# Reordering the beginning of a two-layer cross-attention kernel

## The chip, the cores and the metric

The kernel runs on one core of a Trainium2 chip. The metric is the device time of one execution in microseconds; the figure of a kernel is the median of its runs.

## The reference

x has 4 batches of 256 tokens and 512 columns, the context 4 batches of 64 tokens. The program has four parts, each added to x. The change touches the first, and K and V of the third:

```python
xn = layernorm(x)                                   # over 512 columns
q  = (xn @ Wq0)                                     # 32 heads of 128
kv = concatenate([context, xn], axis=1)             # 64 + 256 = 320 keys a batch
k, v = kv @ Wk0, kv @ Wv0                           # 4 KV heads, each for 8 query heads
x = x + softmax(q @ k.T / sqrt(128)) @ v @ Wo0
x = x + base_and_lora_experts(layernorm(x))
k1, v1 = split(context @ Wkv1 + bkv1)               # third part: 8 KV heads, context alone
x = x + cross_attention(layernorm(x), k1, v1, Wq1, bq1, Wo1, bo1)
x = x + gated_ffn(layernorm(x))
```

## The kernel before

Every product of two float32 matrices is made of three matmuls: both operands are split into a rounded high part and the rest (hi and lo), and hi*hi, lo*hi and hi*lo are summed in PSUM. The high part is a copy on ScalarE, the low part a subtraction, on VectorE in this beginning and on POOL for the weights of attention.

**The beginning** computes all K and V of both attention parts and puts them into DRAM scratch (`kscr0`, `vscr0`, `kscr1`, `vscr1`), from where attention loads them back by group. It is a list of `kv_blocks`, made by weight `chunks` of 256 columns (512 KB each, three buffers `kvw_raw` and, split, `kvw`). Kinds of block: `kx` is K of one head for 512 tokens of x, `kc` K of one head for the 256 context tokens, `vx` V of two heads for 128 tokens of x, `vc` the same for 128 tokens of context, `vT` V of the third part. `kx` is 12 matmuls of 512 columns, all others 12 of 256. The order before: chunk 0 gives two `kc` for the third part; chunk 1, at `n == NX`, gives `kx`, `kc`, `kx` for a first head, then for a second; and so on to 48 blocks. LayerNorm of x (`ln_stats`, `ln_std`, `ln_apply`, the transposes `ln_T`, `ln_hi`, `ln_lo`) stands between chunk 0 and chunk 1.

A block passes through four PSUM banks (`psKV`), two value buffers (`kv_val`) and four staging buffers (`stage`): TensorE sums (`kv_sum`), ScalarE writes the value (`kv_value`, L769 or L772) and then its high copy (L776), VectorE its low part (L1019, `kv_split`), SyncE stores both (`store(n)`, L402 on). TensorE may sum block n when the value of block n - 4 is out; ScalarE may copy block n into staging when the store of block n - 4 has landed (`kv_stored`). `stage` lies over `Q`, `kvw` over `PT`, `kvw_raw` over `prob`, so attention may write these only when the blocks are done.

Each engine's order is written out by hand, with counting semaphores between them. SyncE issues every DMA: the loads of context, x and chunks, the stores, the constants at the start of chunk 4 (`const_loads`), and behind the last stores `first_loads`, with the first Wo, K and V. For the key bias of the third part, TensorE makes a small product per `kc` three blocks later (`bias_group`).

**Attention** of the first part runs 64 steps (16 pairs of heads by 4 batches), software-pipelined: step t makes the Q projection for t, the scores for t - 2, the transposes for t - 3, the product with V for t - 4 and Wo for t - 6. The first steps are unrolled (`known`). Its first scores need Q's copy and low part (L832, L1124), and that copy waits for all stores.

## Time and profile before

| what | value |
|---|---|
| median of 3 runs | 1417.84 us (1417.35 to 1418.2) |
| profiled execution | 1415.03 us, span 1413.2 us |
| TensorE busy in the span | 1349.9 us (96%) |
| first matmul | 8.98 us |
| first scores of attention | 128.81 us |

The span runs from the first to the last instruction of the profiled execution. Times in the timeline are from its start. A busy TensorE is not TensorE at its peak: at half clock the same matmuls take longer.

### The profile page before, as it was taken

How to read it: one execution, taken by the hardware profiler on the slowest of the kernel's cores; microseconds unless marked ns; L12 is line 12 of the kernel's file. 1: busy time of each engine (PE TensorE's matmuls, PEld its weight loads, DVE VectorE, ACT ScalarE, POOL GpSimd, SP SyncE). 2: the span in 40 equal slices, each digit the busy share in tenths (PEclk: the TensorE clock that was granted, in tenths of full speed). 3: DMA queues.
4: the chain of work that ended last, by engine and by line, in shares of the span. 5: the costliest groups of instructions: out<-in, count | busy, mean ns of one | idle time of the engine just before them, and what ended most of it. 6: DMA issues, size and time to landing. Idle time of an engine off the chain costs nothing.

```text
span 1413.2 us, 25272 instructions
## 1 busy us (share of the span) xinstructions
PE 1349.9 (96%) x7464; PEld 1176.5 (83%) x7464; DVE 872.0 (62%) x1834; ACT 707.7 (50%) x1926; POOL 512.1 (36%) x801
## 2 busy tenths in 40 slices
PE   5997999999999999999999897999999988999998
PEld 4896888888888888888888686899999976888886
DVE  6443666666666666666666768777777786334333
ACT  4544554554545445445445324777667664333332
POOL 0012644455445455454444305555555410001001
PEclk8999999999999999999999999999999999999999
DMA  5686100220002200021000103222223012232331
GB/s 178 210 241 202 38 23 16 67 67 26 26 22 56 62 30 30 32 82 35 15 15 1 60 16 99 80 68 75 73 78 108 19 45 83 96 105 90 96 105 67
DMA packets 82405, 100.21 MB, mean 71 GB/s; under 512 B 15857, under 2 KB 50737, under 8 KB 82225
## 3 DMA queue, kind: packets, MB, share of 16 engines
q1 hardware_dynamic: 82352, 99.57, 22.8%
q8 instruction: 26, 0.43, 0.1%
q14 instruction: 27, 0.21, 0.0%
HBM read 82.70 MB, written 16.84 MB: 70 GB/s over the span
## 4 chain that ended last, share of the span: by engine, by line
PE 88%; DVE 4%; SPq 2%; DMA 2%; ACT 2%; issue 1%; POOL 0%; POOLq 0%; ACTq 0%; DVEq 0%
PE bank L1383 26%; PE bank L1385 26%; PE bank L1384 26%; PE bank L1486 6%; DMA vscr<-arena 2%; PE bank L1516 1%; PE bank L1517 1%; PE bank L1633 1%; DVE xnT_lo L1058 1%; DVE xn L1051 1%; PE bank L1420 1%; SPq L423 1%; DVE xres L1307 1%; PE bank L1626 0%; DVE bn L1037 0%
## 5 line engine op out<-in xcount | busy, mean ns | idle before, releaser
L1383 PE MATMUL bank<-arena 128*128 128x320 f32 (+2 forms) x952 | 344.9, 362 | 12.9 <-DVE arena L1124 6.3
L1385 PE MATMUL bank<-arena 128*128 128x320 f32 (+2 forms) x952 | 339.2, 356 | 0.0
L1384 PE MATMUL bank<-arena 128*128 128x320 f32 (+2 forms) x952 | 338.3, 355 | 0.0
L1117 DVE TENSOR_REDUCE negmax<-bank 128x1 f32<-128x320 f32 x256 | 125.8, 491 | 218.3 <-PE bank L1385 218.2
L843 ACT ACTIVATE arena<-bank 128x384 fp32r<-128x384 f32 x256 | 126.1, 493 | 240.6 <-PE bank L1486 240.3
L1383 PEld LDWEIGHTS bank<-arena 128*128 128x128 f32 x952 | 180.5, 190 | 47.8 <-issue 14.3
L1383 PE MATMUL bank<-xnT_hi,arena 128*128 128x512 f32 x512 | 212.1, 414 | 7.6 <-DVE xnT_lo L1058 6.1
L1384 PEld LDWEIGHTS bank<-arena 128*128 128x128 f32 x952 | 180.8, 190 | 32.2
L1385 PE MATMUL bank<-xnT_lo,arena 128*128 128x512 f32 x512 | 202.1, 395 | 0.0
L1384 PE MATMUL bank<-xnT_hi,arena 128*128 128x512 f32 x512 | 201.9, 394 | 0.0
L1385 PEld LDWEIGHTS bank<-arena 128*128 128x128 f32 x952 | 180.5, 190 | 23.5
L664 POOL TENSOR_SCALAR prob<-prob,rinv 128x64 f32<-128x64 f32 x256 | 81.9, 320 | 286.7 <-DVE rinv L1144 286.7
L1136 DVE TENSOR_TENSOR arena<-bank,arena 128x384 fp32r<-128x384 f32 x256 | 140.9, 551 | 24.3 <-ACT arena L843 24.3
L668 POOL TENSOR_SCALAR prob<-prob,rinv 128x320 f32<-128x320 f32 x256 | 137.5, 537 | 42.5 <-POOL prob L664 42.5
L849 ACT ACTIVATE prob<-bank,negmax 128x320 f32<-128x320 f32 x256 | 134.0, 524 | 5.8 <-DVE negmax L1117 5.8
L1486 PE MATMUL bank<-ident,prob 128*128 128x128 f32 x768 | 125.0, 271 | 0.0
L1383 PE MATMUL bank<-arena,xnT_hi 128*128 128x256 f32 (+1 forms) x384 | 114.5, 298 | 8.8 <-ACT prob L914 5.1
L1383 PEld LDWEIGHTS bank<-xnT_hi,arena 128*128 128x128 f32 x512 | 97.1, 190 | 24.2 <-issue 3.9
L1385 PEld LDWEIGHTS bank<-xnT_lo,arena 128*128 128x128 f32 x512 | 97.0, 189 | 21.1
L1385 PE MATMUL bank<-arena,xnT_hi 128*128 128x256 f32 (+1 forms) x384 | 113.7, 296 | 0.0
L1384 PE MATMUL bank<-arena,xnT_lo 128*128 128x256 f32 (+1 forms) x384 | 113.7, 296 | 0.0
L1384 PEld LDWEIGHTS bank<-xnT_hi,arena 128*128 128x128 f32 x512 | 97.5, 190 | 15.9
(142 smaller groups left out, 2441.0 us busy)
## 6 DMA issues: line engine op xcount, KB each, us to landing
wo_raw<-wo SPq DMA_DIRECT2D x24, 512.0 KB, 3.5
wq_raw<-wq SPq DMA_DIRECT2D x32, 256.0 KB, 2.6
wq_raw<-wq1T SPq DMA_DIRECT2D x32, 256.0 KB, 2.7
prob<-gateT SPq DMA_DIRECT2D x28, 256.0 KB, 3.0
prob<-upT SPq DMA_DIRECT2D x28, 256.0 KB, 3.5
wo_raw<-downT SPq DMA_DIRECT2D x28, 256.0 KB, 2.6
vscr<-arena SPq DMA_DIRECT2D x48, 128.0 KB, 2.1
arena<-kscr SPq DMA_DIRECT2D x16, 320.0 KB, 3.6
```

The source lines that it names most:

```text
L423: sp.dma_start(vscr0[h:h + 2, 0:S2, z, 2 * part + half, KT - 1, :].rearrange("h p d -> p h d"), st[S2 * half:S2 * half + S2, z].rearrange( ...
L664: pool.tensor_scalar(prob[:, r, keys:keys + S2], prob[:, r, keys - S2:keys], rinv[:, r, 0:1], 1.0, ALU.mult, ALU.mult).then_inc(a.norm, 1)
L668: pool.tensor_scalar(prob[:, r, 0:keys], prob[:, r, 0:keys], rinv[:, r, 0:1], 1.0, ALU.mult, ALU.mult).then_inc(a.norm, 1)
L843: act.activation(PT[:, 0, (k - 3) % 2, 0:nkt, u * P:(u + 1) * P], psT[u % 2][:, 0:nkt * P].rearrange("p (t q) -> p t q", t=nkt), ACT.Copy) ...
L849: act.activation(prob[:, r, 0:keys], psS[u % 2][:, 0:keys], ACT.Exp, bias=negmax[:, r, 0:1], accum_out=rowsum[:, r, 0:1]).then_inc(a.exp, 1)
L1051: dve.tensor_scalar(xn[:, tt % 4, :], xres[:, tt, :], mv[:, tt, 0:1], rstd[:, tt:tt + 1], ALU.subtract, ALU.mult).then_inc(ln_xn, 1)
L1117: dve.tensor_reduce(negmax[:, r, 0:1], psS[u % 2][:, 0:keys], AX, ALU.max, negate=True).then_inc(a.negmax, 1)
L1136: dve.tensor_tensor(PT[:, 1, (k - 3) % 2, 0:nkt, cols], psT[u % 2][:, 0:nkt * P].rearrange("p (t q) -> p t q", t=nkt), PT[:, 0, (k - 3) % ...
L1383: pe.matmul(dst, wT[0], mv_[0], start=first, stop=False)
L1384: pe.matmul(dst, wT[1], mv_[0], start=False, stop=False)
L1385: return pe.matmul(dst, wT[0], mv_[1], start=False, stop=last)
L1486: last = pe.transpose(psT[u % 2][:, kt * P:(kt + 1) * P], prob[:, r, kt * P:(kt + 1) * P], ident[:])
```

## The change

- The context and the first chunk are loaded and split in two halves each (`head`), in turn; chunk 1 is loaded ahead of x's second part.
- The blocks are reordered: within a chunk of K the `kc` of both heads come first; the `kc` of chunks 0, 1 and 2 come ahead of the first `kx`, those of chunk 3 between chunk 1's two pairs of `kx`. LayerNorm's steps are spread over these blocks.
- The low parts of chunks 1 to 3 are made by POOL.
- The scratch is laid out anew (K's context part apart, V by pairs of heads) so that a store is one DMA (`vc` two instead of eight). K's load becomes two DMAs, V's stays three with shorter runs.
- The first Wo is loaded with the constants, and K and V for the first group at the start of chunk 7 (block 30), ahead of that chunk's later stores, once the blocks of chunks 0 to 5 are stored.
- The last eight blocks use a second staging buffer `stage1`; the last four (`LATE`) are computed inside attention's steps 0 to 3, in two banks. Q's copy waits for the stores of the first 40 blocks alone.
- SyncE's loop over groups is written out.

```diff
         PT = carve(2, 2, KT, 512)
+        stage1 = carve(2, 4, CW)
...
-        kscr0 = nc.dram_tensor("kscr0", (KV0, P, 2, B, KEYS), F32).ap()
-        vscr0 = nc.dram_tensor("vscr0", (KV0, P, 2, B, KT, HD), F32).ap()
+        kscr0 = nc.dram_tensor("kscr0", (KV0, P, 2, B, L), F32).ap()
+        kcscr0 = nc.dram_tensor("kcscr0", (KV0, P, 2, B, S2), F32).ap()
+        vscr0 = nc.dram_tensor("vscr0", (KV0 // 2, P, B, TPB, 2, 2, HD), F32).ap()
+        vcscr0 = nc.dram_tensor("vcscr0", (KV0 // 2, S2, B, 2, 2, HD), F32).ap()
...
-                parts = [("kx", 0, 512), ("kc", 0, B * S2), ("kx", 1, 512)] if y == 0 else [("kc", 0, B * S2)]
-                return [(k, h + j, n, w) for j in range(2) for k, n, w in parts]
+                parts = [("kc", 0, B * S2), ("kx", 0, 512), ("kx", 1, 512)] if y == 0 else [("kc", 0, B * S2)]
+                return [(k, h + j, n, w) for k, n, w in parts for j in range(2)]
...
+        kv_blocks = (kv_blocks[0:4] + kv_blocks[8:10] + kv_blocks[4:6] + kv_blocks[10:12] + kv_blocks[6:8]
+                     + kv_blocks[12:])
+        NB = len(kv_blocks)
         N0 = sum(len(blocks(c)) for c in range(8))
+
+        def head(n):
+
+            d = 2 * (n // 2)
+            if n % 2:
+                cols = slice(d * CW, (d + 2) * CW)
+                return kvw[:, :, 0, cols], kvw_raw[:, 0, cols], (kvw_src[0][:, cols])
+            return None, cT[:, d:d + 2, :], ctxT[:, d:d + 2, :]
...
+        split_after = {4: 12, 5: 13, 6: 16, 7: 18, 8: 28, 9: 30, 10: 40, 11: 42}
+        LATE = NB - 4
+
+        def kv_bank(n):
+
+            return psKV[2 + n % 2] if n >= LATE else psKV[n % 4]
+
+        def staged(n, w):
+
+            return stage1[:, :, n % 4, 0:w] if n >= N0 else stage[:, :, n % 4, 0:w]
...
+            for n in range(4):
+                sp.dma_start(head(n)[1], head(n)[2]).then_inc(head_in[n], 16)
             sp.dma_start(bkv_sb[:], bkv).then_inc(b1_in, 16)
+            x_load(0)
             sp.dma_start(bq_sb[:], bq).then_inc(b1_in, 16)
-            x_load(0)
+            chunk_in(1)
             x_load(1)
-            chunk_in(1)
+            chunk_in(2)
             x_load(2)
             x_load(3)
-            chunk_in(2)
             chunk_in(3)
...
                 elif kind == "vx":
-                    for z in range(2):
-                        sp.dma_start(vscr0[h:h + 2, :, z, part // TPB, part % TPB, :].rearrange("h p d -> p h d"),
-                                     st[:, z].rearrange("p (h d) -> p h d", h=2)).then_inc(done, 16)
+                    sp.dma_start(vscr0[h // 2, :, part // TPB, part % TPB].rearrange("p z h d -> p z (h d)"),
+                                 st).then_inc(done, 16)
                 else:
                     for half in range(2):
-                        for z in range(2):
-                            sp.dma_start(
-                                vscr0[h:h + 2, 0:S2, z, 2 * part + half, KT - 1, :].rearrange("h p d -> p h d"),
-                                st[S2 * half:S2 * half + S2, z].rearrange("p (h d) -> p h d", h=2)).then_inc(done, 16)
+                        sp.dma_start(vcscr0[h // 2, :, 2 * part + half].rearrange("p z h d -> p z (h d)"),
+                                     st[S2 * half:S2 * half + S2]).then_inc(done, 16)
...
-                sp.dma_start(K[:, :, b, :].bitcast(F32), kscr0[g, :, :, b, :]).then_inc(a.k_in[b], 16)
-
-            def load_v(g, b):
+                sp.dma_start(K[:, :, b, 0:L].bitcast(F32), kscr0[g, :, :, b, :]).then_inc(a.k_in[b], 16)
+                sp.dma_start(K[:, :, b, L:KEYS].bitcast(F32), kcscr0[g, :, :, b, :]).then_inc(a.k_in[b], 16)
+
+            def load_v(hp, hh, b):
+
+                g = 2 * hp + hh
                 wait(sp, a.pv, B * (PPG * g - 1) + b + 1 if not isinstance(g, int) or g else 0)
-                sp.dma_start(V[:, :, b, 0:KT - 1, :].bitcast(F32), vscr0[g, :, :, b, 0:KT - 1, :]).then_inc(a.v_in[b], 16)
+                sp.dma_start(V[:, b, 0:KT - 1].rearrange("p t z d -> p (t z) d").bitcast(F32),
+                             vscr0[hp, :, b, :, :, hh, :].rearrange("p t z d -> p (t z) d")).then_inc(a.v_in[b], 16)
                 for z in range(2):
-                    sp.dma_start(V[S2 * z:S2 * z + S2, 0, b, KT - 1, :].bitcast(F32),
-                                 vscr0[g, 0:S2, z, b, KT - 1, :]).then_inc(a.v_in[b], 16)
-
-            def group(g, last):
+                    sp.dma_start(V[S2 * z:S2 * z + S2, b, KT - 1, 0, :].bitcast(F32),
+                                 vcscr0[hp, :, b, z, hh, :]).then_inc(a.v_in[b], 16)
...
+            for n in range(NB):
                 c = starts(n)
-                if c == 1:
-                    chunk_in(4)
-                if c is not None and 1 <= c < len(chunks) - 4:
-                    chunk_in(c + 4)
+                if c is not None and 1 <= c < len(chunks) - 3:
+                    chunk_in(c + 3)
                 if c == 4:
                     const_loads()
+                    load_wo(0)
                 store(n)
-                if n >= N0 + 2 and n % 2:
-                    first_loads((n - N0 - 2) // 2)
+                if c == 7:
+                    for r in range(4):
+                        sp.wait_ge(kv_stored[r], stored(blocks_through(5), r))
+                    for b in range(B):
+                        load_k(0, b)
+                        load_v(0, 0, b)
...
+            for c in range(1, 4):
+                pool.wait_ge(kvw_hi, c)
+                pool.tensor_tensor(kvw[:, 1, c % 3, :], kvw_raw[:, c % 3, :], kvw[:, 0, c % 3, :],
+                                   ALU.subtract).then_inc(kvw_split, 1)
...
+            for n in range(LATE):
+                if n == 0:
+                    split_chunk(1)
                     ln_std(0, 0)
+                if n == 2:
+                    ln_hi(0, 0)
                     ln_std(0, 1)
-                    ln_hi(0, 0)
-                    split_chunk(1)
+                    split_chunk(2)
+                if n == 3:
+                    act.wait_ge(b1_in, 32)
+                    act.activation(bqs[:, 0, :], bq_sb[:], ACT.Copy).then_inc(bq_hi, 1)
+                    act.wait_ge(ones_done, 2)
+                    act.activation(ones_r[:], ones[:], ACT.Copy).then_inc(ones_done, 1)
+                if n == 4:
                     ln_hi(0, 1)
+                    split_chunk(3)
+                if n == 5:
                     ln_std(0, 2)
                     ln_std(0, 3)
-                    split_chunk(2)
                 block_out(n)
-                if n in (NX, NX + 1):
-                    ln_hi(0, n - NX + 2)
-                if starts(n) is not None and 1 <= starts(n) < len(chunks) - 2:
-                    split_chunk(starts(n) + 2)
+                if n in (6, 7):
+                    ln_hi(0, n - 4)
+                for c in range(4, 12):
+                    if split_after[c] == n:
+                        split_chunk(c)
...
-                                    act.wait_ge(kv_stored[n], stored(len(kv_blocks), n))
+                                    act.wait_ge(kv_stored[n], stored(N0, n))
                             act.activation(dst, psQ[kq % 2][:], ACT.Copy).then_inc(a.q_hi, 1)
+                            if known and t < 2:
+                                block_out(LATE + t)
...
+                            if known and s == 0 and u == 0:
+                                act.wait_ge(kvw_split, len(chunks) - 1)
...
+            ln_stats(0, 0)
+            ln_apply(0, 0)
+            for n in range(LATE):
                 if n == 1:
-                    ln_stats(0, 0)
-                if n == NX:
-                    ln_apply(0, 0)
                     ln_stats(0, 1)
                     ln_apply(0, 1)
+                if n == 2:
                     ln_lo(0, 0)
-                    split_chunk(1)
+                if n == 3:
+                    dve.wait_ge(bq_hi, 1)
+                    dve.tensor_tensor(bqs[:, 1, :], bq_sb[:], bqs[:, 0, :], ALU.subtract).then_inc(bq_split, 1)
+                if n == 4:
                     ln_lo(0, 1)
                     ln_stats(0, 2)
+                    ln_stats(0, 3)
...
-                    pe.wait_ge(kv_value, n - 3)
+                    pe.wait_ge(kv_value, n - 1 if n >= LATE else n - 3)
                 if kind == "kx":
                     pe.wait_ge(ln_lo_done, 4 * part + 4)
                 for d in range(DT):
+                    if n == 0 and d % 2 == 0:
+                        pe.wait_ge(head_split, d + 2)
...
+            def late_block(n):
+
+                if n % 2 == 0:
+                    pe.wait_ge(kvw_split, kv_blocks[n][0])
+                kv_block(n)
+
+            for n in range(LATE):
+                if n == 2:
                     ln_T(0, 0)
+                if n == 4:
                     ln_T(0, 1)
-                if starts(n) is not None:
-                    pe.wait_ge(kvw_split, starts(n) + 1)
+                if starts(n):
+                    pe.wait_ge(kvw_split, starts(n))
                 kv_block(n)
-                if n in (NX, NX + 1):
-                    ln_T(0, n - NX + 2)
+                if n in (6, 7):
+                    ln_T(0, n - 4)
...
+                        if known and (t < 2 and u == 3 or t in (2, 3) and u == 1):
+                            late_block(LATE + t)
...
-            pe.wait_ge(kv_value, len(kv_blocks))
             attention()
```

## Rows read from the trace of the kernel before

**Rows 1.** The page: the span, and the chain's shares by engine.
```profile
span 1413.2 us, 25272 instructions
...
PE 88%; DVE 4%; SPq 2%; DMA 2%; ACT 2%; issue 1%; POOL 0%; POOLq 0%; ACTq 0%; DVEq 0%
```

**Rows 2.** TensorE timeline: two projection blocks; start, us, engine, line, operation.
```profile
42.82 0.28 PE L1383 MATMUL bank<-cT_hi,arena 128*128 128x256 f32 x1
...
44.26 0.40 PE L1383 MATMUL bank<-xnT_hi,arena 128*128 128x512 f32 x1
...
47.00 0.28 PE L1383 MATMUL bank<-cT_hi,arena 128*128 128x256 f32 x1
```

**Rows 3.** TensorE timeline, first 37 us and first scores; idle and releaser in brackets.
```profile
8.98 0.55 PE L1383 MATMUL bank<-cT_hi,arena 128*128 128x256 f32 x1 [8.98 <-DVE arena L1012]
...
17.75 1.97 PE L1420 MATMUL bank<-ident,xn 128*128 128x128 f32 x8 [3.40 <-DVE xn L1051]
...
25.32 0.76 PE L1383 MATMUL bank<-xnT_hi,arena 128*128 128x512 f32 x1 [1.50 <-DVE xnT_lo L1058]
...
36.94 0.47 PE L1383 MATMUL bank<-xnT_hi,arena 128*128 128x512 f32 x1 [1.74 <-DVE xnT_lo L1058]
...
117.57 0.50 PE L1383 MATMUL bank<-xnT_hi,arena 128*128 128x512 f32 x1 [1.50 <-ACT kv_val L769]
...
128.81 0.61 PE L1383 MATMUL bank<-arena 128*128 128x320 f32 x1 [5.49 <-DVE arena L1124]
```

**Rows 4.** Windows: busy time by engine, granted clock (1.00 full), DMA share, GB/s.
```profile
core 0: us, PE busy (x) PEld busy (x) DVE busy (x) ACT busy (x) POOL busy (x), PEclk, DMA share, GB/s
...
17.00:18.00 1.00, 0.25 (x1) 0.25 (x2) 0.96 (x3) 0.00 (x0) 0.00 (x0) 0.75 0.43 144
...
31.00:32.00 1.00, 1.00 (x10) 1.00 (x10) 1.00 (x2) 0.97 (x3) 0.00 (x0) 0.92 0.00 0
...
132.00:134.00 2.00, 2.00 (x10) 1.86 (x9) 0.60 (x3) 0.13 (x1) 0.00 (x0) 0.61 0.92 261
```

**Rows 5.** ScalarE timeline: first split, a block's value, table load, copies behind stores.
```profile
4.43 1.06 ACT L744 ACTIVATE cT_hi<-xn 128x1024 fp32r<-128x1024 f32 x1 [2.40 <-DMA xn<-ctxT]
...
11.92 0.48 ACT L769 ACTIVATE kv_val<-bank,bks 128x256 f32<-128x256 f32 x1 [4.34 <-PE bank L1385]
...
15.33 1.28 ACT L783 ACT_TABLE_LOAD   x1
...
64.60 0.60 ACT L772 ACTIVATE kv_val<-bank 128x512 f32<-128x512 f32 x1 [1.91 <-PE bank L1385]
...
77.48 0.42 ACT L776 ACTIVATE arena<-kv_val 128x256 fp32r<-128x256 f32 x1 [4.96 <-DMA kscr<-arena]
...
127.34 1.08 ACT L832 ACTIVATE arena<-bank 128x512 fp32r<-128x512 f32 x2 [9.22 <-DMA vscr<-arena]
```

**Rows 6.** SyncE timeline: DMA issues (x8, x1, x2) of stores and first loads.
```profile
85.90 6.07 SPq L423 DMA_DIRECT2D vscr<-arena  x8
...
116.85 0.63 SPq L442 DMA_DIRECT2D arena<-kscr  x1
...
120.39 1.26 SPq L448 DMA_DIRECT2D arena<-vscr  x2
```

**Rows 7.** DMA view of the first 40 us: GB/s in each us.
```profile
GB/s 0 16 188 418 407 326 383 399 412 397 404 410 406 414 332 94 118 144 0 0 0 0 0 0 139 381 4 0 0 0 0 0 0 111 287 352 351 208 35 0
```

**Rows 8.** VectorE timeline: LayerNorm of two tiles, statistics and scaling.
```profile
13.22 1.28 DVE L1037 BATCH_NORM_STATS2 bn<-xres 128x6 f32<-128x512 f32 x2
...
17.15 1.00 DVE L1051 TENSOR_SCALAR xn<-xres,mv,rstd 128x512 f32<-128x512 f32 x2
```

**Rows 9.** POOL timeline: its subtractions of 512 and of 1024 columns.
```profile
79.07 1.29 POOL L638 TENSOR_TENSOR arena<-wq_raw,arena 128x512 fp32r<-128x512 f32 x1
...
121.02 2.40 POOL L647 TENSOR_TENSOR arena<-wo_raw,arena 128x1024 fp32r<-128x1024 f32 x1
```

**Rows 10.** VectorE timeline, one subtraction; its line's min, median and longest, ns.
```profile
79.21 1.44 DVE L1019 TENSOR_TENSOR arena<-kv_val,arena 128x256 fp32r<-128x256 f32 x1
...
L1019 DVE TENSOR_TENSOR arena<-kv_val,arena x48: 403/426/1436, 12.9 to 118.1; 128x256 fp32r<-128x256 f32 x40, 128x512 fp32r<-128x512 f32 x8
```

More of the change, by code:

```diff
@@ L353, in starts @@
             c = kv_blocks[n][0]
-            return c if n == 0 or kv_blocks[n - 1][0] != c else None
-        def ends(n):
-            c = kv_blocks[n][0]
-            return c if n + 1 == len(kv_blocks) or kv_blocks[n + 1][0] != c else None
+            return c if c not in [blk[0] for blk in kv_blocks[:n]] else None
         def blocks_through(c):
-            return sum(len(blocks(k)) for k in range(c + 1))
+            return 1 + max(n for n, blk in enumerate(kv_blocks) if blk[0] == c)
+        split_after = {4: 12, 5: 13, 6: 16, 7: 18, 8: 28, 9: 30, 10: 40, 11: 42}
[4 more added lines that the diff above has]
+            return stage1[:, :, n % 4, 0:w] if n >= N0 else stage[:, :, n % 4, 0:w]
         block = ctx.enter_context(nc.Block())
@@ L512, in _ @@
                 load_wo(dp + 1)
[L513 to L515 removed]
+            group(0, 1, False)
+            group(1, 0, False)
+            group(1, 1, True)
             sp.wait_ge(a0.T, UNITS * STEPS)
```

134 lines of the change are left out of this document (61 added, 73 removed).

## The prediction

> **What bounds the kernel now.** The page gives a span of 1413.2 us inside an execution of 1415.03 us, and its chain of waits lies 88% on TensorE [rows 1]. So the kernel is worth what TensorE does not lose, and the change touches the stretch in which it loses: everything before the first scores. I read the TensorE timeline from its start to those scores, then looked up who releases each gap.
>
> First the work without loss. At full speed a projection block of 256 columns takes 1.44 us (42.82 to 44.26) and one of 512 takes 2.74 (44.26 to 47.00) [rows 2]. Before the first scores (128.81 us) TensorE does 40 blocks of 256 (57.6 us), 8 of 512 (21.9), eight products for the key bias of three matmuls of 256 (a quarter block, 0.36 each: 2.9), the transposes of x (four pairs of tiles; 1.97 us a pair at half clock, so about 1.0: 4.0) and two Q projections (5.5): 91.9 us. So 36.9 us are lost, and 2.2 behind that: the first scores come after 5.49 idle, and the clock is back only at about 133.3 (the window 132 to 134 shows 0.61), 4.5 us at half speed [rows 2, 4].
>
> Where they go: at 36.94 us 11.4 us of work are done (three blocks of 256, one of 512, four pairs of transposes, one bias product), so 25.5 are lost there. The first matmul waits until 8.98 for the whole context and the whole first weight chunk to land and be split in two; then TensorE runs out of context blocks and sits through LayerNorm (3.40, then more gaps before 25.32), at half clock: granted 0.75 of full in the window 17 to 18 and full again only from 31 [rows 3, 4]. The record says full speed before 17, but that is not how it ran: 24 matmuls of 256 from 8.98 to 14.35 (17.75 less 3.40) are 0.22 us apiece against 0.12 later. From 36.94 to the scores another 11.4 go: 5.49 idle at the end, 1.50 just before, and some 4.4 in small stops. Their releaser is a store: ScalarE waits 9.22 us for stores of V before it may write Q over the staging buffers [rows 5], and SyncE needs 6.07 us to issue the eight DMAs of a block of V's context [rows 6]. Lost in all 25.5 + 11.4 + 2.2 = 39.1.
>
> **The change, part by part.** *Halves and order of the first loads.* The DMA record runs at about 400 GB/s from 3 us on; summed, 0.26 MB have passed at 3.15, 0.52 at 3.75, 1.05 at 5.05, 1.57 at 6.5, 2.1 at 7.9 [rows 7]. The 512 KB context is taken up at 4.43 [rows 5], 0.65 after its bytes pass. So the four halves land at 3.8, 4.4, 5.05 and 5.7, x's first part at 7.1, chunk 1 at 8.6. A half costs ScalarE 0.55 (half of 1.06) and VectorE about 0.65 (its 128x512 operations take 0.64 [rows 8]): TensorE starts at 5.8 instead of 8.98, gets its second half at 7.1, and ends the first two blocks at 11.0.
>
> *LayerNorm earlier, all context blocks first.* ScalarE now splits chunk 1 (8.6 to 9.65), loads the table for the square root (1.28) and has std at 11.2; VectorE scales two tiles (1.00) [rows 5, 8], TensorE transposes from 12.0 to 14.0, and the second pair of context blocks follows at once. From 12.0 it has work without a gap of LayerNorm's making, so I let the clock rise at 17.5; before, 5.7 us of closely spaced matmuls came ahead of the rise (25.32 to 31) [rows 3, 4]. The third pair of context blocks covers LayerNorm of tiles 2 and 3, and the first blocks on x follow.
>
> *Chunks 1 to 3 subtracted on POOL.* A 128x1024 subtraction there is 2.40 us [rows 9]. On POOL these three stand ahead of Wq, which lands only after block 16, so nobody waits behind them. They do not lie on TensorE's path (chunk 2: 16.1 to 18.5, wanted at 20), but may on VectorE's: beside a POOL subtraction of 1.29 that began at 79.07, VectorE's subtraction of 79.21, whose sort takes 0.43, took 1.44 and ended 0.29 behind POOL's [rows 9, 10]. VectorE is due for such a one (block 1) 0.1 us after POOL starts on chunk 2. I let it wait for POOL's end: 2.4 us on VectorE, through which the bias's second half comes at 20.7 when TensorE wants it at 18.5: 2.2 us lost. If POOL is second, nothing is. The Trainium skill (SBUF — State Buffer, "SBUF: two separate sides") states that a VectorE operation with two SBUF inputs and a GpSimd operation exclude each other for the whole instruction; the trace agrees with its 1.44. By the rule the loss is the 2.2 of my sum; by the row's delay taken as it stands (1.0) it would be about 0.8.
>
> Carried on so, the first four blocks on x and all transposes end at 33.1, with six blocks of 256, two of 512, four pairs and three bias products done: 19.2 of work, 13.9 lost instead of 25.5.
>
> *One DMA per store.* SyncE issues one where it issued two, and two for a context block of V instead of eight. The small stops of 4.4 and the 1.50 (5.9) have this queue behind them; I leave 1.0 of them.
>
> *Constants and the first Wo at chunk 4.* Before, block 15 was ready at 64.4 (taken up at 64.60) and the copy of block 20, which waits for block 16's store, ran only at 77.48, 4.96 idle [rows 5]: 13.1 later, just as TensorE came to block 25 (nine blocks and two bias products, 13.7). The load of Wo, 512 KB or 1.3 us at 400 GB/s, now goes ahead of that store; with POOL's 2.40 on Wo beside VectorE's work I take 1.5 lost (0 to 4).
>
> *K and V for the first group at block 30.* Twenty DMAs stand in SyncE's queue ahead of block 31's store, 0.63 us each as those of before (0.63 and 1.26 for two [rows 6]): 12.4 us. Block 30's store is out 2.0 us after the block (value 0.48, copy 0.42, subtraction 0.43, waits, the issue itself), so block 31's comes at 14.4 and lands some 3 later, at 17.4. ScalarE's copy of block 35 needs that buffer, and TensorE's block 40 needs block 36's value, behind that copy: 18.4. TensorE gets there 9 blocks and two bias products after block 30, 13.7. So it stands 4.7 us. That is longer than the 3.2 us after which the clock had fallen at 17.5 [rows 3, 4], so 2.2 more as at the scores. If the stores get through in time the cost is 0; at 0.9 us an issue it is 12.5.
>
> *Four blocks inside attention.* They are 5.8 us of TensorE either way; the 0.9 that each costs ScalarE and the 0.43 of VectorE lie beside its own 1.44 [rows 2, 5, 10]. Q no longer waits for all stores, only for those of the first 40 blocks, since the last eight have a buffer of their own; K, V and Wo are there. So 5.49 and the 2.2 of half clock go. Chunk 11 is loaded late by SyncE's delay (lands at about 26.4 after block 30, split 27.4); Q's copy is due at 28.7, so it is covered; without that cover each us late shows in full.
>
> *In attention*, K comes in two DMAs and V in runs of 512 bytes; four per group of sixteen steps, on a queue that is idle there: nothing.
>
> **The sum.** After: 13.9 + 1.0 + 1.5 + 4.7 + 2.2 = 23.3 lost, against 39.1: 15.8 less. 1415.03 - 15.8 = 1399.2 for an execution like the profiled one. The runs shown have a median of 1417.84, 2.8 above it; 15.8 off that is **1402.0**, the forecast.
>
> **Rivals.** *The stores hold.* The K and V issues overlap or ScalarE has more room, TensorE never stands at block 40: 6.9 better, 1395.1. For it: eight to nine blocks of room; against: twenty times 0.63.
>
> *The clock stays low through the beginning.* If the gaps left (1.0 before 12.0, 2.2 at 18.5, others) keep TensorE at half speed until the first blocks on x are done, the 12.6 us of work between 17.5 and 33.1 take twice as long, less 3.0 of waiting that they hide: 9.6 worse, 1411.6. For it: from 17.5 to 31 that is what happened before; against: the gaps were 1.5 to 3.4 then. The Trainium skill (TensorE: Matmul & The Clock Gate, "HAM oscillation") describes bursts between waits that run at the low clock again and again; the trace agrees for 17.5 to 31.
>
> *Issues cost more.* V's loads now have four runs a partition instead of two. At 0.9 us each TensorE stands 10.3: 5.6 worse, 1407.6.
>
> *Slower.* The same block of twenty DMAs decides it alone: each 0.05 us more per issue costs 1.0, so at 1.41 the 15.8 are gone, and at 1.55 the kernel is 2.8 slower, 1420.6. Below 0.40 each there is no stall at all; no DMA among these rows costs over 0.76 (6.07 for eight), so I give this little.
>
> **How the numbers follow.** Forecast 0.47 (its own range 1398 to 1406), stores hold 0.2, dear issues 0.13, low clock 0.1, slower 0.05, the rest 0.05 close to no change. The range 1393.5 to 1411 takes in the first three and part of the fourth. A change of 0.2% (2.8 us) is about what can be told from none: faster 0.91, within 0.04, slower 0.05.
>
> **What would show it.** First matmul near 5.8; first block on x near 25 and the second closed near 33; VectorE's subtraction of block 1 near 2.4 us long or its neighbour POOL late; a gap of 4 to 5 us in TensorE near the first of the last eight blocks, with ScalarE waiting for a store; no gap before the first scores, which come near 111. Wrong if that gap is absent or twice as long, or if the granted clock is 0.50 beyond 20 us.

## The result, and the profile after

The changed kernel takes **1413.36 us** (median of 8 runs, 1409.78 to 1415.18) where the kernel before takes 1418.51 (8 runs, 1415.98 to 1419.93): a ratio of 0.9962 [0.995, 0.9974]. It is 5.2 us faster, where 15.8 were forecast, and lies 2.4 us above the range. The two profiled spans differ by 2.8 (1413.2 and 1410.4). Executions of one kernel lie up to 3.6 us from their median in these runs and up to 6.7 in those below, and the profiled one of before was a short one (1415.03).

The page of the changed kernel, the lines that answer to [rows 1]:

```profile
span 1410.4 us, 25122 instructions
...
PE 89%; DVE 4%; DMA 2%; ACT 1%; SPq 1%; issue 1%; POOL 0%; POOLq 0%; ACTq 0%; DVEq 0%
```

TensorE's timeline of the changed kernel, against [rows 3]: its stops of over 0.7 us up to 160 us, and the first scores (118.57):

```profile
6.26 0.55 PE L1427 MATMUL bank<-cT_hi,arena 128*128 128x256 f32 x1 [6.26 <-DVE arena L1041]
8.64 0.58 PE L1427 MATMUL bank<-cT_hi,arena 128*128 128x256 f32 x1 [0.76 <-DVE arena L1041]
...
14.14 1.32 PE L1466 MATMUL bank<-ident,xn 128*128 128x128 f32 x8 [1.83 <-DVE xn L1089]
...
22.15 0.37 PE L1427 MATMUL bank<-arena,bqs 128*4 128x256 f32 x1 [2.52 <-DVE bqs L1110]
...
72.00 0.39 PE L1427 MATMUL bank<-arena,xnT_hi 128*128 128x256 f32 x1 [3.05 <-ACT kv_val L792]
...
102.28 0.55 PE L1427 MATMUL bank<-cT_hi,arena 128*128 128x256 f32 x1 [6.25 <-ACT kv_val L792]
...
118.57 0.31 PE L1427 MATMUL bank<-arena 128*128 128x320 f32 x1
...
137.40 0.61 PE L1427 MATMUL bank<-arena 128*128 128x320 f32 x1 [5.41 <-POOL prob L688]
```

The beginning is shorter, and the stop of 5.49 us that stood before the first scores is gone. But there are three stops that the kernel before did not have, at 72, 102 and 137, and each is followed by a stretch at half clock. Windows of the changed kernel, as [rows 4]:

```profile
core 0: us, PE busy (x) PEld busy (x) DVE busy (x) ACT busy (x) POOL busy (x), PEclk, DMA share, GB/s
...
4.00:5.00 1.00, 0.00 (x0) 0.00 (x0) 0.21 (x1) 0.87 (x2) 0.00 (x0) 1.00 0.77 242
...
15.00:16.00 1.00, 1.00 (x7) 1.00 (x6) 1.00 (x3) 0.93 (x2) 0.00 (x0) 0.50 0.91 363
...
23.00:24.00 1.00, 1.00 (x6) 1.00 (x5) 0.81 (x2) 0.16 (x1) 0.00 (x0) 0.50 0.94 314
26.00:27.00 1.00, 1.00 (x10) 0.91 (x10) 1.00 (x3) 0.82 (x3) 0.68 (x1) 1.00 0.83 205
...
75.00:76.00 1.00, 1.00 (x7) 1.00 (x6) 0.61 (x2) 0.60 (x2) 0.00 (x0) 0.50 0.00 0
...
104.00:106.00 2.00, 2.00 (x11) 2.00 (x11) 1.09 (x3) 1.83 (x6) 0.00 (x0) 0.50 0.96 327
...
138.00:140.00 2.00, 2.00 (x9) 1.76 (x8) 0.76 (x2) 0.79 (x2) 0.97 (x3) 0.50 0.11 42
```

At 0.50 a matmul of 256 columns starts 0.21 us after the one before it (75 to 76), at 1.00 it starts 0.12 after it (26 to 27); the number in brackets counts all that overlap the window. The column is no guide ahead of the clock's first fall: it reads 1.00 from the start, but the first matmuls, too, start 0.21 apart, up to 11.4. Taking from each microsecond what the granted clock lacks of 1.00, the half clock costs 1.7 us behind the stop at 72 (0.50 from 73.0 to 76.3), 2.4 behind that at 102 (to 107.0) and 1.9 behind that at 137.

Who releases them is read on ScalarE (its timeline; [rows 5] before):

```profile
4.13 0.63 ACT L768 ACTIVATE cT_hi<-xn 128x512 fp32r<-128x512 f32 x1 [2.10 <-DMA xn<-ctxT]
4.76 0.63 ACT L766 ACTIVATE arena<-prob 128x512 fp32r<-128x512 f32 x1
6.21 0.63 ACT L768 ACTIVATE cT_hi<-xn 128x512 fp32r<-128x512 f32 x1 [0.82 <-DMA xn<-ctxT]
7.23 0.63 ACT L766 ACTIVATE arena<-prob 128x512 fp32r<-128x512 f32 x1 [0.39 <-DMA prob<-wkv]
10.30 1.06 ACT L774 ACTIVATE arena<-prob 128x1024 fp32r<-128x1024 f32 x1 [2.44 <-DMA prob<-wk]
...
71.25 0.42 ACT L796 ACTIVATE arena<-kv_val 128x256 fp32r<-128x256 f32 x1 [6.73 <-DMA kscr<-arena]
...
101.44 0.42 ACT L796 ACTIVATE arena<-kv_val 128x256 fp32r<-128x256 f32 x1 [9.67 <-DMA vscr<-arena]
```

The stops at 72 and 102 are those of the prediction: ScalarE's copy waits for the store that frees its staging buffer. But the two stores are late for different reasons, as SyncE's queue below shows. The one for 102 is issued late: it starts at 98.78, behind the twenty K and V transfers (85.84 to 98.74), and has landed 2.6 us later. The one for 72 is issued at 62.81 and takes 8.4 us to land. Ahead of it stand chunk 7, the constants and Wo, 2.3 MB issued from 57.92 on (Wo itself takes 8.2 us), and the DMA engines are fully busy from 62 to 72 (1.01). The third has another cause. It is seen on SyncE's queue (as [rows 6]; an entry's time over all its DMAs includes the waits between them):

```profile
62.33 0.43 SPq L455 DMA_DIRECT2D wo_raw<-wo  x1
62.81 1.36 SPq L434 DMA_DIRECT2D kscr<-arena  x2
...
85.84 0.59 SPq L460 DMA_DIRECT2D arena<-kscr  x1
...
97.58 1.16 SPq L470 DMA_DIRECT2D arena<-vcscr  x2
98.78 0.59 SPq L438 DMA_DIRECT2D vscr<-arena  x1
...
108.61 22.43 SPq L436 DMA_DIRECT2D vscr<-arena  x8
131.22 0.96 SPq L451 DMA_DIRECT2D wq_raw<-wq  x2
```

and on POOL:

```profile
134.19 0.62 POOL L655 TENSOR_SCALAR arena<-wq_raw 128x512 fp32r<-128x512 f32 x1 [6.08 <-DMA wq_raw<-wq]
134.89 1.26 POOL L658 TENSOR_TENSOR arena<-wq_raw,arena 128x512 fp32r<-128x512 f32 x1
...
136.61 0.53 POOL L688 TENSOR_SCALAR prob<-prob,rinv 128x320 f32<-128x320 f32 x1 [0.17 <-POOL prob L684]
```

The last of the eight stores in the entry at 108.61 are those of the four blocks inside attention. They wait, and Wq of the second pair stands behind them: it is issued at 131.22, POOL splits it from 134.19, POOL's scaling of the probabilities stands behind the split, and TensorE waits for that until 137.40.

By these rows the loss after the change is 16.2 in the beginning (all transposes are done at 35.4, with the 19.2 of work that the prediction counts there), 4.75 at 72 (3.05 + 1.7), 8.65 at 102 (6.25 + 2.4) and 7.3 at 137 (5.4 + 1.9): 36.9, against 39.1 before. That leaves 2.2, and the spans show 2.8. Of the 16.2, the four waits up to 22.15 are 11.4 and the half clock is most of the rest. The first scores confirm the sum: ahead of them stand 89.0 us of work (the 91.9 less two late blocks), which leaves 29.6 lost, as 16.2 + 4.75 + 8.65 do.

### The profile page after: what moved, and what is told of

Read it like the earlier page. It is cut to its first block, busy times and chain, and to the rows that moved or that the text cites. A ratio compares the mean times of both kernels' runs of the same rounds, so it can differ in the third digit from the quotient of the medians.

```text
span 1410.4 us, 25122 instructions
## 1 busy us (share of the span) xinstructions
PE 1349.6 (96%) x7464; PEld 1178.9 (84%) x7464; DVE 871.8 (62%) x1833; ACT 709.9 (50%) x1928; POOL 518.7 (37%) x804
## 4 chain that ended last, share of the span: by engine, by line
PE 89%; DVE 4%; DMA 2%; ACT 1%; SPq 1%; issue 1%; POOL 0%; POOLq 0%; ACTq 0%; DVEq 0%
PE bank L1427 27%; PE bank L1429 26%; PE bank L1428 26%; PE bank L1539 6%; PE bank L1573 1%; PE bank L1574 1%; PE bank L1689 1%; DMA kscr<-arena 1%; DVE xn L1089 1%; DVE xnT_lo L1096 1%; DVE xres L1351 1%; PE bank L1466 1%; PE bank L1682 0%; DMA prob<-wk 0%; DVE arena L1330 0%
## 5 line engine op out<-in xcount | busy, mean ns | idle before, releaser
L1427 PEld LDWEIGHTS bank<-arena 128*128 128x128 f32 x952 | 179.8, 189 | 46.3 <-issue 12.9
```

Source lines behind the costliest of these rows:

```text
L1427: pe.matmul(dst, wT[0], mv_[0], start=first, stop=False)
```

## Experiments

Each experiment is one edit to the changed kernel unless it says otherwise; its ratio, with its interval, is to runs of the kernel before on the same chip. The changed kernel, run again beside the first three, gave 1412.64 us, 0.9968 [0.9956, 0.9979], with the same three stops (2.56, 6.67, 5.36 us). The end of the stretch is marked by SyncE's first load behind the first attention (prob<-wbT): it is issued at 780.37 there, at 780.89 in the first profile and at 784.17 in the kernel before. This mark is in every trace.

**Wq of the second pair ahead of the late stores.**

```diff
+                if n == LATE:
+                    load_wq(1, 0)
+                    load_wq(1, 1)
                 store(n)
...
```

> Changed kernel, but the two Wq loads of the second pair stand in SyncE's queue ahead of the last four stores instead of behind them. Theory of the queue: the gap near 137 comes from these loads, which wait in order behind the stores of blocks computed inside attention; it goes, 5.4 us idle and about 2.0 of half clock behind it, so 7.4 us (0.5%) less than the changed kernel. Rival, the pipeline's own filling: the releaser named is POOL's normalisation, which is late at attention's start whatever Wq does; then the gap keeps 4 us or more and the time stays.

Measured: 1403.99 us, 0.9913 [0.9895, 0.9931], 8.65 below the changed kernel beside it; the mark comes at 771.39, 9.0 earlier. The stop near 137 is gone. SyncE's timeline of this kernel has Wq between the two halves of what was one entry:

```profile
106.90 7.62 SPq L436 DMA_DIRECT2D vscr<-arena  x4
114.57 1.10 SPq L451 DMA_DIRECT2D wq_raw<-wq  x2
115.71 13.21 SPq L436 DMA_DIRECT2D vscr<-arena  x4
```

So the order in this queue is the cause, shown by the edit that does nothing else.

**The twenty K and V transfers spread over blocks 30 to 37.**

```diff
+                if 30 <= n < 38:
+                    if n % 2:
+                        load_v(0, 0, (n - 30) // 2)
+                    else:
+                        load_k(0, (n - 30) // 2)
```

> Changed kernel, but the twenty early DMAs of K and V go two or three behind each of the stores of blocks 30 to 37 instead of all behind block 30's. Theory of the queue: the gap of 6.25 us near 102 is the time in which no store is issued; it goes, with about 2.1 us of half clock, 8.3 us (0.6%) less than the changed kernel. Rival, the transfers: 2.6 MB of K and V fill the DMA engines and the stores land late wherever these are issued; then a gap of 3 us or more stays, or is spread over several.

Measured: 1411.83 us, 0.9956 [0.9942, 0.9969]: 0.8 gained, which is not clear of the noise, and not 8. The long stop became three. TensorE's stops there in this kernel:

```profile
98.87 0.39 PE L1429 MATMUL bank<-cT_hi,arena 128*128 128x256 f32 x1 [0.72 <-ACT kv_val L794]
...
101.63 0.47 PE L1429 MATMUL bank<-xnT_hi,arena 128*128 128x512 f32 x1 [1.07 <-ACT kv_val L791]
...
107.71 0.36 PE L1429 MATMUL bank<-cT_hi,arena 128*128 128x256 f32 x1 [3.08 <-ACT kv_val L791]
```

SyncE is busy without a pause from 87 to 107: per block some 2.2 us of issues against TensorE's 1.44. My expectation, that the place alone counted, was wrong: the sum of the issues did. The rival, the transfers, has a part in the last stop: the stores issued at 90.54 and 93.12 land 2.4 us later, but the one issued at 101.68 takes 5.0, and the copy that waits for it holds up ScalarE until 106.79 and so TensorE until 107.71.

**Fewer of them there, and none there.** The first edit moves the eight K transfers behind the stores of blocks 12 to 15; the second, in another kernel, moves all twenty behind the store of block 41.

```diff
+                if 12 <= n < 16:
+                    load_k(0, n - 12)
...
-                        load_k(0, b)
```

```diff
-                if c == 7:
+                if n == 41:
```

> Changed kernel with one edit: the eight K transfers are issued behind the stores of blocks 12 to 15, the twelve others (V and the value chunk) stay behind the store of block 30. Theory (what stops TensorE for 6.3 to 6.7 us near 101 is the sum of the issue times on SyncE's queue, 0.6 us each, in blocks 30 to 37): with eight issues fewer, 4.9 us less in that queue, the stop falls to about 1.5 us and the half clock behind it goes, so the time falls by 6 to 7 us, to about 1406. Rival 1 (the stop is set by the store of the value chunk and its return from DRAM, not by the issues): the stop keeps 5 us or more and the time stays. Rival 2 (the issues cost the same at their new place): a new stop of some 3 to 5 us appears between 38 and 65, and the time gains less than 3 us.

> Changed kernel with one part moved: the twenty K and V transfers are issued behind the store of block 41 instead of block 30, about where the kernel before had them. Theory (the early place cost 8.35 us because blocks 31 to 37 stand behind it, and nothing needs K and V early): the stop near 101 and its half clock go, and the first scores wait at most 2 to 3 us, since the first batch's five transfers lead; the time falls by 5 to 7 us, to about 1407. Rival (the stores of blocks 42 and 43 and K come late at the new place, so that TensorE stands at the first scores instead): a stop of 6 us or more between 105 and 135 in place of the one near 101, and the time stays within 2 us of the changed kernel or rises.

Measured: 1406.21 us, 0.9926 [0.991, 0.9942], and 1406.95 us, 0.9933 [0.9913, 0.9953]. With twelve issues (7.9 us of queue where twenty took 12.9) the stop is 0.80 (that near 71 is 3.87); with none it is gone, and 2.46 come in attention, where a late block's copy waits 3.0 us for its store behind the K and V block. TensorE in the one, then in the other:

```profile
96.47 0.36 PE L1431 MATMUL bank<-cT_hi,arena 128*128 128x256 f32 x1 [0.80 <-ACT kv_val L796]
```

```profile
116.21 0.39 PE L1427 MATMUL bank<-arena 128*128 128x320 f32 x1 [2.46 <-ACT prob L882]
```

So 5 us less of issue time shortened the stop by 5.5 to 5.9. K and V at block 30 cost 5 to 6 us and bought nothing: they can come about where they came before. The Trainium skill (DMA: Bandwidth & Descriptors, "Issuing engines are not separate DMA queues") calls the sequencer's time to initiate a DMA usually small beside the DMA itself. For one transfer the rows agree (0.60 us of issue, 3.1 to landing on the page of the profile); for twenty in one queue they show that it is the issue that counts: the store behind them landed 2.6 us after its own issue.

**Two transfers per store again.**

```diff
+                for z in range(2):
+                    if kind == "kx":
+                        sp.dma_start(kscr0[h, :, z, 2 * part:2 * part + 2, :].rearrange("p b k -> p (b k)"),
+                                     st[:, z]).then_inc(done, 16)
...
```

> Changed kernel with one part undone: each store is two transfers again, one for the high and one for the low part (four for a context block of V), over the new layout. Theory (SyncE's issue time of 0.6 us per transfer sets the queue's pace): two issues take 1.2 to 1.3 us of the 1.44 that a block lasts, so the blocks alone still get through, but the stop near 101 grows by the eight added issues in blocks 30 to 37, about 4.9 us, and that near 72 by 1 to 2 us: the time rises by 5 to 8 us, to about 1419. Rival (the second issue goes through while the first is under way and costs nothing that TensorE sees): the time stays within 1.5 us of the changed kernel.

Measured: 1419.51 us, 1.0004 [0.9993, 1.0015]; the mark comes at 787.21, 6.8 later than in the changed kernel beside the first three. Without this part the change gains nothing. The expected size came, at other places: the stops near 72 and 102 stayed (2.79, 5.95) and two new ones stand where a chunk's load comes late behind the stores of context blocks:

```profile
88.44 0.39 PE L1428 MATMUL bank<-arena,xnT_hi 128*128 128x256 f32 x1 [3.10 <-ACT kv_val L793]
...
120.67 0.58 PE L1428 MATMUL bank<-cT_hi,arena 128*128 128x256 f32 x1 [3.14 <-ACT kv_val L790]
```

**Constants and Wo spread.** First the eight loads one behind each store of blocks 8 to 15; then, on top, chunk 7 asked for two blocks earlier.

```diff
-                if c == 4:
-                    const_loads()
-                    load_wo(0)
                 store(n)
+                if 8 <= n < 16:
+                    const_load(n - 8)
...
```

```diff
+                if n == 14:
+                    chunk_in(7)
...
```

> Changed kernel, but the seven constant loads and the first Wo go one behind each of the stores of blocks 8 to 15 instead of all ahead of block 16's. Theory of the burst: block 16's store lands 8.4 us after its issue because these loads are in flight ahead of it; the gap of 3.05 us near 72 goes, with 1.5 of half clock, 4.5 us (0.3%) less than the changed kernel. Rival: the store is late for what is issued behind it (a chunk and V's stores move in the same 8 us), or the loads now delay the stores of the 512-column blocks; then a gap of 2 us or more stays there or comes earlier.

> The kernel with the constants spread over the stores of blocks 8 to 15 (e3_const_spread), with one more edit: chunk 7 is asked for two blocks earlier. Theory (after the spread ScalarE waits for chunk 7, which stands behind Wo in the same queue): the stop of 1.8 us near 66 is gone, and the time falls by about 1.8 us against e3_const_spread, to about 1408.5. Rival (chunk 7 is late by the time of its transfer beside Wo and not by its place): the stop stays at 1.5 us or more and the time is that of e3_const_spread, about 1410.4.

Measured: 1410.36 us, 0.9952 [0.9936, 0.9969], then 1408.03, 0.9939 [0.9922, 0.9955]. The first moved the wait from the store to chunk 7, as ScalarE of the first kernel shows; the second removed the stop.

```profile
64.56 1.06 ACT L778 ACTIVATE arena<-prob 128x1024 fp32r<-128x1024 f32 x1 [5.95 <-DMA prob<-wv]
```

By medians the two are worth 4.6 us, the price that the trace gave this step. Their intervals overlap, so the 2.3 of each alone is not shown.

**The four late blocks ahead of attention,** on the kernel with Wq first.

```diff
-        LATE = NB - 4
+        LATE = NB
...
```

> The kernel with the weights of the second pair ahead of the late stores (e1_wq_first, 1404.0), with one part of the change undone: the last four blocks are computed ahead of attention again, with their own staging buffer kept. Theory (the four blocks inside attention give TensorE work while the first Q goes through ScalarE and VectorE, and moving them back lays that chain bare): a stop of 2 to 5 us ahead of the first scores, with half clock behind it the time rises by 3 to 7 us, to 1407 to 1411. Rival (the second staging buffer alone removed the stop, and the place of the four blocks is worth nothing): the time stays within 1.5 us of 1404.

Measured: 1410.15 us, 0.9938 [0.9926, 0.9951], against 0.9913 with the blocks inside: about 3.5 us, with intervals that just overlap. TensorE shows three more stops, 2.7 together:

```profile
115.08 0.39 PE L1431 MATMUL bank<-cT_hi,arena 128*128 128x256 f32 x1 [1.26 <-DVE arena L1055]
...
126.58 0.38 PE L1431 MATMUL bank<-arena 128*128 128x320 f32 x1 [0.65 <-ACT prob L886]
...
135.72 0.39 PE L1431 MATMUL bank<-arena 128*128 128x320 f32 x1 [0.80 <-DVE arena L1170]
```

The size is that of the theory, the mechanism only in part: no single long stop ahead of the scores, but a wait for chunk 11, which comes late behind K and V, and two short ones. So most of the old 5.49 was taken away by parts of the change that this kernel keeps, such as the second staging buffer, with Q's copy waiting for fewer stores, and the single stores. They were not tested apart. The blocks' place is worth some 3 us by these ratios, and only once Wq is not behind their stores.

**VectorE beside POOL.** In the changed kernel VectorE's subtraction of block 1 takes 2.61 us beside POOL's of chunk 2:

```profile
13.20 1.34 DVE L1089 TENSOR_SCALAR xn<-xres,mv,rstd 128x512 f32<-128x512 f32 x2
...
17.77 2.61 DVE L1058 TENSOR_TENSOR arena<-kv_val,arena 128x256 fp32r<-128x256 f32 x1
...
11.44 2.36 POOL L645 TENSOR_TENSOR arena<-prob,arena 128x1024 fp32r<-128x1024 f32 x1 [9.45 <-ACT arena L774]
17.64 2.45 POOL L645 TENSOR_TENSOR arena<-prob,arena 128x1024 fp32r<-128x1024 f32 x1 [3.84 <-ACT arena L774]
```

LayerNorm's scaling at 13.20 is held too, beside POOL's subtraction of chunk 1: the first of its two instructions takes 0.88 where the median is 0.55, and ends 0.28 behind POOL's, as block 1's subtraction ends 0.29 behind that of chunk 2. TensorE's stop at 14.14 waits for this scaling.

One kernel moves block 1's subtraction ahead of LayerNorm's statistics of tiles 2 and 3; another gives the three subtractions to VectorE.

```diff
                 if n == 1:
+                    block_out(n)
                     ln_stats(0, 1)
...
```

```diff
-            for c in range(1, 4):
-                pool.wait_ge(kvw_hi, c)
-                pool.tensor_tensor(kvw[:, 1, c % 3, :], kvw_raw[:, c % 3, :], kvw[:, 0, c % 3, :],
-                                   ALU.subtract).then_inc(kvw_split, 1)
...
                 if n == 3:
+                    split_chunk(2)
...
```

> Changed kernel with one edit: VectorE's subtraction of block 1 stands ahead of its LayerNorm statistics of tiles 2 and 3, so it is meant to run before the overlap with POOL's own subtraction. Theory (the wait of TensorE for the bias row, 2.5 us near 22, comes from VectorE being held 2.6 us in that subtraction beside POOL): the wait falls to about 1 us and the time falls by about 1.5 us, to about 1411. Rival (the wait's end is set by something else, or the time is taken back by a later wait): the wait keeps 2 us or more and the time stays within 0.7 us of the changed kernel.

> Changed kernel with one part undone: the low parts of chunks 1 to 3 are made by VectorE (1.22 us each) and not by POOL. Theory (VectorE is held about 2.2 us beyond its own 0.4 by POOL's subtraction of chunk 2): no subtraction of VectorE in the first 25 us takes over 1.3 us, VectorE pays 1.2 for chunk 2 instead of 2.2, the bias row comes about 1 us earlier, and the time falls by 0.5 to 1.5 us. Rival (VectorE's own 3.7 us for three chunks, in its busiest stretch, cost more than the hold): LayerNorm or the bias row comes no earlier, and the time stays or rises by up to 2 us.

Measured: 1411.43 us, 0.9963 [0.9951, 0.9975], and 1411.76, 0.9967 [0.9955, 0.998]: neither differs from the changed kernel. In the first the wait for the bias row falls to 1.28, but that for the second half of the first loads, where nothing was edited, is 2.10 instead of 0.76; and the hold passes on to the next subtraction, of block 2 (VectorE, then POOL of that kernel):

```profile
18.91 1.28 DVE L1096 TENSOR_TENSOR xnT_lo<-bank,xnT_hi 128x512 fp32r<-128x512 f32 x2
20.11 1.41 DVE L1058 TENSOR_TENSOR arena<-kv_val,arena 128x256 fp32r<-128x256 f32 x1
...
18.78 2.45 POOL L645 TENSOR_TENSOR arena<-prob,arena 128x1024 fp32r<-128x1024 f32 x1 [4.18 <-ACT arena L774]
```

Beside the same POOL instruction two subtractions of 512 columns that read a bank take 1.28, as long as in the second kernel, which has no POOL subtraction there (1.28 at 17.75). By the Trainium skill (SBUF — State Buffer, "SBUF: two separate sides") VectorE's operations with two SBUF inputs, or in a two-port mode, share an exclusive lock with GpSimd. The subtractions held here have two, and those that read a bank have one and are not held, so the trace agrees for these; that the scaling, also with one, runs in a two-port mode is not shown. In the second kernel nothing is held (the two scalings take 1.00 at 13.19), the bias row is done at 20.60 instead of 22.01, and yet TensorE waits 2.98 for it, since by the spacing of its matmuls it ran at full clock from 12 on and came sooner. When the half clock is there in the first 30 us differs from one profiled execution to another: up to 11.4, 15 to 18 and 22 to 25 in the changed kernel; up to 18.8 and not again with Wq first, where nothing was edited in that stretch (the clock column reads 1.00 throughout there). What decides it is open.

**Whole loads at the start.**

```diff
-            for n in range(4):
-                sp.dma_start(head(n)[1], head(n)[2]).then_inc(head_in[n], 16)
+            sp.dma_start(cT[:], ctxT).then_inc(head_in[0], 16)
+            sp.dma_start(kvw_raw[:, 0, :], kvw_src[0]).then_inc(head_in[1], 16)
...
```

> Changed kernel with one part undone: the context and the first chunk are each loaded by one transfer, and still split in halves. Theory (halves move at 240 GB/s where whole loads move at 400): the context is taken up near 4.5 and the first chunk near 5.9 instead of 7.2 for the last half, chunk 1 near 8.8 instead of 10.3; TensorE begins near 7.0 instead of 6.3 and waits no more for its second half, and LayerNorm's chain comes 1 to 1.5 us earlier: the time falls by 1 to 2 us. Rival (the rate at the start is set by the chip's start and not by the size of a transfer): the first chunk is up no earlier than 6.8, TensorE begins at 7.8 or later and the time rises by 0.5 to 1.5 us.

Measured: 1409.67 us, 0.9937 [0.9924, 0.995], against 0.9962 and 0.9968 with halves. ScalarE of this kernel has the first chunk at 6.15, whole, where the last half came at 7.23, and chunk 1 0.4 earlier:

```profile
6.15 0.63 ACT L766 ACTIVATE arena<-prob 128x512 fp32r<-128x512 f32 x1 [1.13 <-DMA prob<-wkv]
...
9.86 1.06 ACT L774 ACTIVATE arena<-prob 128x1024 fp32r<-128x1024 f32 x1 [2.04 <-DMA prob<-wk]
```

One window of the same microsecond as above has the engines fully busy:

```profile
4.00:5.00 1.00, 0.00 (x0) 0.00 (x0) 0.00 (x0) 0.61 (x1) 0.00 (x0) 1.00 1.01 362
```

TensorE begins at 7.65, not 7.0, but makes no stop at 8.64, and that at 14.14 is 0.59. The profiled execution is the longest of the five, and its mark comes only 0.4 earlier, so where the 3 us between the medians lie is not shown. The halves of the loads gain nothing; splitting in halves a load that comes whole does as well or better.

**All repairs together.** The first kernel has Wq first, constants spread with chunk 7 early, K behind blocks 12 to 15, V behind blocks 30, 32, 34 and 36, and the moved subtraction; the second has K and V behind block 41 in place of the last three; the third is the first with whole loads and the subtraction where it was.

> All edits together: weights of the second pair ahead of the late stores, constants spread over blocks 8 to 15 with chunk 7 two blocks earlier, K behind blocks 12 to 15, V spread over blocks 30 to 36, the subtraction of block 1 first. Theory (the four waits are separate and their prices add): 8.6 us for the weights, about 4.5 for the constants and chunk 7, about 7 for K and V, about 1.5 for the subtraction, together about 21.5 us below the changed kernel, so about 1391. Rival (the queue of SyncE has no room left between the stores, so that what is moved out of one place stops another): two or more of the stops stay at 2 us or more, and the time is 1398 to 1404.

> The repairs together with another place for K and V: weights of the second pair ahead of the late stores, constants spread over blocks 8 to 15 with chunk 7 two blocks earlier, and all twenty K and V transfers behind the store of block 41. Theory (what hurt was the place among blocks 31 to 37 alone): 8.6 for the weights, 4.6 for the constants and chunk 7, 5.9 for K and V, together 19 below the changed kernel: 1393 to 1396, with stops of 3 us at most after 30 us. Rival (K and V late and the weights behind them in one queue hold the second pair's projection or the late stores): a stop of 3 us or more with half clock behind it between 95 and 135, and 1400 or more.

> All repairs of e8_all except the moved subtraction, with the context and the first chunk loaded whole. Theory (whole loads bring chunk 1 and LayerNorm 0.4 us earlier and remove the wait for the second half): 1394 to 1396, TensorE begins near 7.6 and its stops before 25 us sum to at most 3.5 us where e8_all had 5.3. Rival (the later beginning takes that back, and the half clock in the first 30 us, there in some executions and not in others, decides): within 1.5 us of e8_all, or slower by up to 2 us.

Measured: 1395.35 us, 0.9841 [0.9824, 0.9858]; 1396.44, 0.9859 [0.9844, 0.9874]; 1393.93, 0.9836 [0.9822, 0.985]. The third is the best kernel here, though its interval overlaps the first's: 1.6% below the kernel before, and 18 us below the changed one by the two ratios (0.9836 and 0.9962). In the first the mark comes at 760.29, 20.1 earlier than in the changed kernel, so up to there the four prices add (20.9 by the medians of the single edits; 6.4 of these are from the kernel that moves K alone, and the 1.2 of the subtraction is within the noise). In the second the prices do not add: 19 were expected, the medians give 16.2 and the mark 15.0. K and V behind block 41 leave a stop of 2.58 at 114.79, and the bias row one of 4.00 at 22.00 with half clock behind it. The rest of its span, where nothing was edited, is 634.8 us, against 629.0 to 630.1 in eleven of the seventeen profiles and 631.2 to 634.7 in the other five; that is part of the spread of executions seen above, and its cause was not tested. In the third, whose mark is 1.1 later than the first's, all that is left behind the first matmul up to 160 us is the wait for LayerNorm (1.28 at 13.35) and that for the bias row, with half clock behind it:

```profile
21.33 0.37 PE L1441 MATMUL bank<-arena,bqs 128*4 128x256 f32 x1 [4.01 <-DVE bqs L1124]
```

## Why the prediction was wrong

The direction was right; the size was not, by 13.6 us of the sum. Step by step:

- **"Four blocks inside attention"** was priced at nothing and cost 7.3 (8.65 by the run that puts Wq ahead of their stores). This is the step that failed. It looked at who waits for the blocks' values and at their buffers, but not at what stands behind their stores on SyncE: a store issued inside attention is in front of every load of attention in the same queue, and Wq of the second pair is the first. The gap before the first scores did go, as it said, and mostly without these blocks' new place, as the run with them ahead of attention shows.
- **"Constants and the first Wo at chunk 4"**: 1.5 forecast, 4.75 measured. The place and the releaser were right (the store behind Wo). The sum counted Wo's own 512 KB as 1.3 us; the store took 8.4 us to land, with 2.3 MB issued ahead of it, TensorE stood 3.05, and the 1.7 of half clock that follows was left out.
- **"K and V for the first group at block 30"**: 4.7 + 2.2 forecast, 6.25 + 2.4 measured. Right in mechanism, in releaser and nearly in size (twenty issues in 12.9 us where it took 12.4, a store that landed 2.6 us after its issue where it took some 3). That most of it could be saved was shown by the late place.
- **"Halves and order of the first loads"**: the first matmul was forecast at 5.8, the second half at 7.1, chunk 1 at 8.6; they came at 6.26, 8.64 and 10.30. The sum took the rate of whole loads, about 400 GB/s [rows 7], for halves, which ran at 162 to 242 between 3 and 7 us. All transposes end at 35.4, not 33.1: 16.2 lost instead of 13.9. The waits in it are 11.4 where the forecast had 9.0 (5.8, 1.0 and 2.2), which is the whole difference.
- **"Chunks 1 to 3 subtracted on POOL"**: the hold was forecast at 2.4 us and is 2.61, by the whole instruction and not by the 1.0 of [rows 10]. But the 2.2 us of TensorE put beside it are not its price: where VectorE makes these low parts itself, at 1.2 each, and is not held, the time is the same. That POOL also holds the scaling of LayerNorm, for 0.34, was not foreseen.
- **The clock** was to rise at 17.5 and stay. In this execution it rose at 11.4 and fell twice (15 to 18, 22 to 25), so the sign of being wrong, 0.50 beyond 20, came. The half clock took some 4.8 (16.2 less 11.4 of waits), as in the forecast (13.9 less 9.0); that is luck, for the course was another. The rival of a low clock until the first blocks on x are done is not what happened: these start at 27.97 at full speed.
- **"One DMA per store"** was to leave 1.0 of 5.9 us of small stops. None over 0.7 us is left beside those above, and undoing it costs 5 to 7 us.

In sum 16.2 + 4.75 + 8.65 + 7.3 = 36.9 against the 23.3 forecast, a gain of 2.2 against 15.8. Of the rivals, the low clock came nearest in time (1411.6) but by another mechanism, as said. "Issues cost more" (1407.6) did not come either: issues cost 0.65 (twenty in 12.9), near the 0.63 of [rows 6], and of V's four loads with shorter runs three took 0.60 and one 0.94.

## What to carry to other kernels

Where one queue issues everything, write down its whole order and add up its issue times per stage, and the bytes that are still moving ahead of each store: a transfer moved earlier costs whoever stands behind it, and an instruction moved later carries its store in front of all that comes next. Price both before the engines are looked at. Spreading transfers helps only where the queue has room between the work's own; otherwise take issues away, or move them to a stage that has room.

## What the runs showed of the hardware

- From 3 to 7 us, with the context and the first chunk loaded in halves (512 columns, 2 KB a partition), the DMA engines moved 162 to 242 GB/s at 0.72 to 0.77 busy; with both loaded whole (4 KB a partition) 277 to 430, fully busy (1.01 to 1.06). The loads issued behind them move in the same windows.
- Beside a POOL subtraction, VectorE's subtractions of two SBUF inputs were held (2.61 us, or 1.41 for the next one when the first was moved away) and so was a scaling of one (0.88 instead of 0.55), each ending 0.28 or 0.29 behind POOL's; two subtractions that read a bank kept their 0.64.
- A store of 256 KB landed 2.6 us after its issue when it stood behind the K and V loads, and 8.4 after it with 2.3 MB of loads issued in the 4.9 us ahead of it.
- The clock column reads 1.00 before the first fall, whatever the speed: with Wq first, the matmuls of 256 columns start 0.21 us apart up to 18.8 under a column of 1.00.
- The half clock can come when the stop is over: after 3.05 us of waiting that ended at 72.00 the clock was full for another microsecond and 0.50 from 73.0. In the stop of 6.25 that ended at 102.28 it fell at about 100.2, inside it.
